# A gated-attention and mixture-of-experts kernel: beginning rearranged, residual on TensorE, routing from the un-normalised x1

### What does this kernel compute?

```python
x = x + attention(layernorm(x))       # rms-normed q, k, v; state_t = exp(g_t)*state_(t-1) + k_t v_t; o = q state
                                      # o rms-normed per head, times silu(x @ Wg), then @ Wo
xf = layernorm(x)                     # rows of the second norm
logits = xf @ w_g.T                   # (2048, 8)
top_logits, top_idx = top_k(logits, 2)
probs = softmax(top_logits)
rank = place of the token in its expert's queue, first choices of all tokens before second choices
buf[expert, rank] = xf   where rank < 640
h = square(relu(buf @ c_fc)); expert_out = h @ c_proj
x = x + sum over the two choices of probs * expert_out[expert, rank]
```

### Which lines change?

The loads of x come in five groups in place of four, with the key and value weights directly behind the first, and each set of weights has a semaphore of its own. The first norms of sequences 0 and 1 are made by VectorE and those of 2 and 3 by GpSimd, into a tile of their own; from sequence 4 on ScalarE makes them as before. The shift of the first norm is made by VectorE for a whole group at once. TensorE adds x to the output projection by a matmul with the identity, and ScalarE copies the sum to x1. The router takes x1 itself: its weights are centred over the channels, which takes the mean out; the logits are then those of the normed row times a positive number per token, so the order of the experts is the same, and the gap of the two best is multiplied by that token's reciprocal deviation ahead of the exponential. In all lists the routing is called one step earlier.

```diff
+GROUPS = ((0, TT), (TT, 2 * TT), (2 * TT, 4 * TT), (4 * TT, 6 * TT), (6 * TT, SEQS * TT))
+EARLY = 4
+WARM_START, WARM = 4, 18
@@ SyncE
             load_x(0)
+            sp.dma_start(wk_s[:, :], wk).then_inc(S["w_kv"], 16)
+            sp.dma_start(wv_s[:, :], wv).then_inc(S["w_kv"], 16)
             load_x(1)
...
@@ GpSimd
+            def norm_early(q):
+                pool.wait_ge(S["ln1_rs"], 6)
+                for n in range(q * TT, (q + 1) * TT):
+                    nc.gpsimd.tensor_scalar(xn_early[:, n, :], xall[:, n, :], ln1_mv[:, n, 0:1], ln1_rstd[:, n:n + 1],
+                                            ALU.subtract, ALU.mult).then_inc(S["xn23_ready"], 1)
             def step(s, b, o):
                 if within(s, SEQS):
                     read_out(s, b, 1)
-                if within(s - 3, SEQS):
-                    dispatch(s - 3, o, 0, 0)
+                if within(s - 2, SEQS):
+                    dispatch(s - 2, b, 0, 1)
                 if within(s, SEQS):
                     read_out(s, b, 2)
-                if within(s - 3, SEQS):
-                    dispatch(s - 3, o, 1, 0)
                 if within(s - 2, SEQS):
-                    dispatch(s - 2, b, 0, 1)
                     dispatch(s - 2, b, 1, 1)
+                    dispatch(s - 2, b, 0, 0)
+                    dispatch(s - 2, b, 1, 0)
+                if s == -1:
+                    norm_early(2)
                 if within(s + 1, SEQS):
                     read_out(s + 1, o, 0)
+                if s == 0:
+                    norm_early(3)
...
@@ ScalarE
+            def keep_x1(q, b):
+                act.wait_ge(S["x1_ps"], q + 1)
+                nc.scalar.copy(x1[:, q * TT:(q + 1) * TT, :], OT[b][:, 0:T].rearrange("p (t c) -> p t c", t=TT)).then_inc(S["x1_ready"], 1)
             def exp_gap(q):
-                act.wait_ge(S["top"], q * 2 + 1)
+                act.wait_ge(S["gap_ready"], q + 1)
+                act.wait_ge(S["ln2"], q * 2 + 2)
                 for t in range(TT):
-                    nc.scalar.activation(e_gap[:, t:t + 1], top[:, t, 0:1], ACT.Exp, bias=top[:, t, 1:2],
-                                         scale=-1.0).then_inc(S["egap"], 1)
+                    nc.scalar.activation(e_gap[:, t:t + 1], gap[:, t:t + 1], ACT.Exp,
+                                         scale=ln2_rstd[:, t:t + 1]).then_inc(S["egap"], 1)
@@ VectorE, ahead of the steps
+            first_stats(0)
+            norm_early(0)
+            first_stats(1)
+            late_setup()
+            norm_early(1)
@@ VectorE, the step (second half)
                     second_stats(s - 1)
...
                     second_mean(s - 1)
+                    best(s - 1)
+                    best_index(s - 1)
+                    gap_of_two(s - 1)
...
                 if within(s + 1, SEQS):
+                    log_norms(s + 1)
                     log_sigmoid(s + 1)
-                    log_norms(s + 1)
                 if within(s - 1, SEQS):
                     second_shift(s - 1)
...
+                    one_hot(s - 1)
+                    add_hot(s - 1)
@@ TensorE
             def project_o(q, b):
...
                 for t in range(TT):
-                    last = nc.tensor.matmul(OT[b][:, t * C:(t + 1) * C], yT[:, t * P:(t + 1) * P], wo_s[:, :], start=True, stop=True)
+                    nc.tensor.matmul(OT[b][:, t * C:(t + 1) * C], ident[:, :], xall[:, q * TT + t, :], start=True, stop=False)
+                    last = nc.tensor.matmul(OT[b][:, t * C:(t + 1) * C], yT[:, t * P:(t + 1) * P], wo_s[:, :], start=False, stop=True)
@@ TensorE, the step
                 if within(s + 1, SEQS):
                     expand_v(s + 1, o, 0)
+                if within(s - 1, SEQS):
+                    transpose_x1(s - 1)
                 if within(s + 2, SEQS):
                     transpose_x(s + 2)
-                if within(s - 2, SEQS):
-                    count(s - 2)
...
                 if within(s + 1, SEQS):
                     expand_v(s + 1, o, 1)
                 if within(s, SEQS):
                     reduce(s, b, 2)
+                if within(s - 1, SEQS):
+                    logits(s - 1)
+                if within(s, SEQS):
                     reduce(s, b, 3)
...
+                if within(s, SEQS):
                     mean_o(s, b)
                 if within(s - 1, SEQS):
+                    count(s - 1)
```

More of the change, by code:

```diff
@@ L218, in _ @@
             load_x(0)
+            sp.dma_start(wk_s[:, :], wk).then_inc(S["w_kv"], 16)
+            sp.dma_start(wv_s[:, :], wv).then_inc(S["w_kv"], 16)
             load_x(1)
-            for dst, src in ((wk_s, wk), (wq_s, wq), (wg_s, wg), (wv_s, wv), (wgt_s, wgt), (wo_s, wo)):
-                sp.dma_start(dst[:, :], src).then_inc(S["weights"], 16)
-            sp.dma_start(router_rows[:, :], w_g).then_inc(S["w_router"], 16)
+            sp.dma_start(wgt_s[:, :], wgt).then_inc(S["w_gates"], 16)
+            sp.dma_start(wq_s[:, :], wq).then_inc(S["w_q"], 16)
+            sp.dma_start(wg_s[:, :], wg).then_inc(S["w_gates"], 16)
             load_x(2)
             load_x(3)
+            sp.dma_start(router_rows[:, :], w_g).then_inc(S["w_router"], 16)
+            sp.dma_start(wo_s[:, :], wo).then_inc(S["w_o"], 16)
+            load_x(4)
             for b in range(2):
@@ L330, in dispatch @@
             def dispatch(q, b, t, c):
-                if t == 0 and c == 1:
+                if t == 0:
                     if q == 0:
@@ L361, in step @@
                     pool.wait_ge(S["filled"], EXPERTS * 16)
-            steps(step, SEQS)
-            dispatch(SEQS - 1, (SEQS - 1) % 2, 0, 0)
-            dispatch(SEQS - 1, (SEQS - 1) % 2, 1, 0)
+            for s in range(-2, SEQS + 1):
+                step(s, s % 2, 1 - s % 2)
+            for c in range(TOP_K):
+                for t in range(TT):
+                    dispatch(SEQS - 1, (SEQS - 1) % 2, t, c)
             pool.wait_ge(S["cleared"], (-(-CLEAR // (ST * C)) + OWN * -(-N // P // ST)) * 16)
@@ L399, in first_norms @@
                 nc.scalar.activation(ln1_rstd[:, part], ln1_log[:, part], ACT.Exp, scale=-0.5).then_inc(S["ln1_rs"], 1)
[L400 to L403, removed]
             def norm_x(q):
-                act.wait_ge(S["ln1_shift"], (q + 1) * TT)
-                if since(q, 1):
+                act.wait_ge(S["ln1_shift"], 1 if q * TT < GROUPS[3][1] else 2)
+                if since(q, EARLY + 1):
                     act.wait_ge(S["xT_ps"], q)
@@ L522, in normed_rows, with copy_x1T @@
                                          scale=ln2_rstd[:, t:t + 1]).then_inc(S["xn2_ready"], 1)
-            def copy_xn2(q):
-                act.wait_ge(S["x2T_ps"], q + 1)
-                nc.scalar.copy(xn2T[:, :], TA[:, T:2 * T]).then_inc(S["x2T_ready"], 1)
+            def copy_x1T(q):
+                act.wait_ge(S["x1T_ps"], q + 1)
+                nc.scalar.copy(x1T[:, :], TA[:, T:2 * T]).then_inc(S["x1T_ready"], 1)
             def exp_gap(q):
-                act.wait_ge(S["top"], q * 2 + 1)
+                act.wait_ge(S["gap_ready"], q + 1)
+                act.wait_ge(S["ln2"], q * 2 + 2)
                 for t in range(TT):
-                    nc.scalar.activation(e_gap[:, t:t + 1], top[:, t, 0:1], ACT.Exp, bias=top[:, t, 1:2],
-                                         scale=-1.0).then_inc(S["egap"], 1)
+                    nc.scalar.activation(e_gap[:, t:t + 1], gap[:, t:t + 1], ACT.Exp,
+                                         scale=ln2_rstd[:, t:t + 1]).then_inc(S["egap"], 1)
             first_norms(0)
             def step(s, b, o):
-                if within(s - 2, SEQS):
-                    exp_gap(s - 2)
                 if within(s + 1, SEQS):
                     gate_abs(s + 1)
-                if within(s + 2, SEQS):
+                if within(s + 2, SEQS) and s + 2 >= EARLY:
                     norm_x(s + 2)
@@ L544, in step @@
                     gate_exp(s + 1)
+                if within(s - 1, SEQS):
+                    keep_x1(s - 1, o)
+                if within(s + 1, SEQS):
                     log_means(s + 1)
@@ L547, in step @@
                 if within(s - 1, SEQS):
+                    copy_x1T(s - 1)
                     log_var(s - 1)
                     norm_x1(s - 1)
-                if within(s + 1, SEQS):
+                if s == -1:
+                    first_norms(2)
+                    norm_kv(0)
+                if within(s, 2):
+                    first_norms(s + 3)
+                if within(s + 2, SEQS):
+                    copy_xn(s + 2, b)
+                if s == -2:
+                    first_norms(1)
+                if s == -1:
+                    decays(0, 0)
+                    sigmoid(0)
+                if within(s, SEQS - 1):
                     norm_kv(s + 1)
@@ L692, in late_setup, with norm_early, first_shift @@
                                             float(HD), None, ALU.mult).then_inc(S["setup"], 1)
+            def norm_early(q):
```

(93 more changed lines are left out.)

88 lines of the change are left out of this document (36 added, 52 removed).

### What does the profiler show before the change?

The page is one execution under the profiler, slowest core; times in us unless marked ns, Lnnn a source line. Parts: engine busy times, 40 slices in busy tenths (PEclk is TensorE's granted clock), DMA queues, the critical chain, the costliest instruction groups (busy, mean ns, idle before and its releaser), DMA issues.

```text
span 225.9 us, 3827 instructions
## 1 busy us (share of the span) xinstructions
PE 183.9 (81%) x1167; PEld 160.8 (71%) x1167; DVE 170.5 (75%) x510; ACT 120.0 (53%) x306; POOL 111.4 (49%) x121
## 2 busy tenths in 40 slices
PE   7739897997979798896964796998999899999300
PEld 5438685886858586784842685998999899999300
DVE  4688898999999999998966503765866857776843
ACT  4667587949679594945355203825426336244100
POOL 8004261526839394875736750053744736547700
PEclk9997999999999999997697589999999999999955
DMA  4899993000000000000001114333625616139667
GB/s 105 237 276 203 290 403 138 0 0 26 13 25 25 15 24 25 24 26 24 12 13 49 50 47 118 105 91 109 186 55 155 178 36 195 36 111 320 207 221 222
DMA packets 27700, 24.82 MB, mean 110 GB/s; under 512 B 2560, under 2 KB 22032, under 8 KB 27680
## 3 DMA queue, kind: packets, MB, share of 16 engines
q1 hardware_dynamic: 24032, 19.30, 30.5%
q0 software_dynamic: 2304, 4.24, 5.7%
q10 hardware_dynamic: 1344, 1.05, 1.4%
HBM read 12.44 MB, written 12.66 MB: 111 GB/s over the span
## 4 chain that ended last, share of the span: by engine, by line
PE 32%; DVE 31%; DMA 11%; ACT 10%; issue 9%; POOL 2%; POOLq 1%; DVEq 0%; SPq 0%; ACTq 0%
PE bank L1276 12%; DVE state L750 10%; PE wide L1247 9%; DMA xe<-slots 6%; DVE wide L737 5%; PE bank L1088 3%; PE bank L1234 2%; DVE qs L758 2%; POOL slots L339 2%; DVE zg_ls L700 2%; DMA own_in<-own 2%; PE bank L1089 2%; DVE v_lo L715 1%; DVE ln_st L783 1%; DVE log_sum L722 1%
## 5 line engine op out<-in xcount | busy, mean ns | idle before, releaser
L375 POOL DMA_INDIRECT pairs<-y,tags x30 | 29.3, 977 | 36.8 <-DVE y L986 31.6
L339 POOL DMA_INDIRECT slots<-rows,slot x32 | 31.8, 992 | 30.3 <-DVE slot L857 19.0
L318 POOL TENSOR_TENSOR qs<-state,qT 128x512 f32<-128x512 f32 x24 | 30.8, 1284 | 29.1 <-DVE state L750 28.3
L750 DVE TENSOR_TENSOR_SCAN state<-decay,wide 128x512 f32<-128x512 f32 x32 | 38.6, 1207 | 0.1
L1276 PE MATMUL bank<-w,h 128*128 128x128 f32 x320 | 37.3, 275 | 0.2 <-DVE h L961 0.2
L1276 PEld LDWEIGHTS bank<-w,h 128*128 128x128 f32 x320 | 36.7, 192 | 0.4 <-DVE h L961 0.4
L1129 PE MATMUL wide<-qs,pick 128*128 128x256 f32 x128 | 32.8, 388 | 0.4 <-DVE qs L758 0.4
L1129 PEld LDWEIGHTS wide<-qs,pick 128*128 128x128 f32 x128 | 24.0, 194 | 6.7 <-issue 3.1
L589 ACT CAST x_hi<-bank 128x384 fp32r<-128x384 f32 (+1 forms) x16 | 6.7, 423 | 36.3 <-PE bank L1234 36.3
L954 DVE TENSOR_TENSOR h<-h_relu 128x640 f32<-128x640 f32 x28 | 23.1, 823 | 3.3 <-ACT h_relu L602 2.9
L1114 PE MATMUL wide<-v_hi,spread 128*128 128x256 f32 x64 | 22.8, 377 | 2.8 <-DVE v_lo L715 2.5
(11 more groups left out here) (151 smaller groups left out, 413.7 us busy)
## 6 DMA issues: line engine op xcount, KB each, us to landing
slots<-empty_rows SPq DMA_DIRECT2D x8, 325.0 KB, 9.0
xe<-slots SPq DMA_DIRECT2D x8, 325.0 KB, 3.3
w<-L_ffn_c_fc SPq DMA_DIRECT2D x8, 256.0 KB, 3.9
w<-L_ffn_c_proj SPq DMA_DIRECT2D x8, 256.0 KB, 3.7
pair_in<-pairs SPq DMA_DIRECT2D x4, 512.0 KB, 5.9
pairs<-zero_rows SPq DMA_DIRECT2D x6, 320.0 KB, 6.8
own<-zero_rows SPq DMA_DIRECT2D x6, 320.0 KB, 7.6
own_in<-own SPq DMA_DIRECT2D x6, 256.0 KB, 3.7
```

The source lines that it names most:

```text
L318: nc.gpsimd.tensor_tensor(qs[:, j % 2, :].rearrange("p (e t) -> p e t", e=2), state[:, j % 2, :].rearrange("p (e t) -> p e t", e=2), qT[:, ...
L339: nc.gpsimd.indirect_dma_start(out=slots, out_offset=bass.IndirectOffsetOnAxis(ap=slot[:, q, t, c:c + 1].bitcast(u32), axis=0), in_=rows[: ...
L375: nc.gpsimd.indirect_dma_start(out=table, out_offset=bass.IndirectOffsetOnAxis(ap=tags[:, b, j, 1:2].bitcast(u32), axis=0), in_=y[:, b, j, ...
L750: nc.vector.tensor_tensor_scan(state[:, j % 2, :], decay[:, b, :], VE[j % 2], 0.0, ALU.mult, ALU.add).then_inc(S["scan_done"], 1)
```

### How fast was the old version?

| | before |
|---|---|
| median of 3 runs | 227.15 us (227.07 to 229.18) |
| profiled execution: its own time / its span | 227.67 us / 225.9 us |
| busy: PE, PEld, DVE, ACT, POOL | 183.9, 160.8, 170.5, 120.0, 111.4 us |
| mean granted clock of TensorE | 0.928 of full speed |

### Did it help?

Change in run time: +3.6%.

| | before | changed |
|---|---|---|
| median (4 runs each, taken together) | 227.94 us (227.07 to 229.18) | 236.52 us (234.96 to 238.45) |
| ratio | | 1.0361, 95% interval 1.0304 to 1.0418 |
| profiled execution: its own time / its span | 227.67 / 225.9 us | 238.45 / 236.5 us |
| busy: PE, DVE, ACT, POOL | 183.9, 170.5, 120.0, 111.4 us | 190.0, 175.0, 118.8, 114.9 us |

The account below looks back on a forecast made before the run. Three stretches decide: ScalarE on the chain at the beginning, VectorE pacing the loop, GpSimd's indirect stores at the end. Gains 3.7 + 0.3 + 2.4 = 6.4 us off 227.15 give 220.8 us, range 218.0 to 224.5.

Parts of the forecast that it names:

- The beginning: Up to sequence 1: norms off ScalarE, split weight semaphore, earlier log-norms; about 1.3, 1.4 and 1 us, together 3.7 us gained.
- The loop: Steady steps, paced by VectorE: residual addition removed, tiny subtraction added, possible wait for logits; 0.3 us gained in all, least certain.
- the wait for logits: In each step, VectorE's top-two search behind expansion and reduction matmuls that wait for the last scan; about half a microsecond.
- The residual: In each loop step, VectorE loses the residual addition of 0.41 us; the copy of x1 goes to ScalarE.
- The end: Final indirect stores: last slots about 2.3 us earlier, only four stores behind them; last ends near 131.1, 2.4 us gained.
- The strongest way to the other side: Logits wait over 1 us in seven steps, decays delayed, beginning yields 1 us: about 229.5 us; slower by over 1% 0.04.

### Why was the prediction wrong?

The forecast was 220.8 us (218.0 to 224.5), faster with a chance of 0.87; measured were 236.52 us against 227.94, ratio 1.0361 (1.0304 to 1.0418). **The main cause is the changed order of VectorE's list, in two places: the top-two search, which needs logits of the same step, stands in front of the log work that the next sequence's first scan needs, and the slot arithmetic stands in front of the output gate that TensorE waits for.** VectorE idled 1.12 us in front of the search in each steady step, and the step (first scan to first scan of neighbouring sequences) grew from 12.90 to 14.67 us. With the log work alone put ahead of the search the kernel took 229.79 us, ratio 1.0069 to the kernel before (1.0027 to 1.0111): 6.7 us of the loss came back, and the step fell by 0.94 us. With the output gate alone put ahead of the slot arithmetic it took 231.19 us, ratio 1.0149 (1.0091 to 1.0207): 5.3 us back, 0.87 us a step. With both, the last sequence's gate put first at the end too, and all of the change's operations kept, it took 225.53 us, ratio 0.9886 (0.9844 to 0.9929): 11.0 us less than the changed kernel.

**The beginning** (forecast 3.7 us gained, of which 2.7 by the first scan) was right as far as it went: the first scan starts 2.97 us earlier, sequence 1's 3.57. But the sum stopped there, and sequence 2's starts only 0.50 us earlier. In that step GpSimd's norms of sequence 3 (1.57 us) stand in front of its product for sequence 0's gate. With the two swapped the step fell from 14.91 to 13.89 us, which explains a third of the 3.07 us given back. Most of the rest is work that now falls into this step, the first search and the statistics of four tiles: VectorE was busy 13.10 us in it, against 11.11 before.

**The loop** (forecast 0.3 us gained) is the step that failed: the five steps from sequence 2 to 7 lost 8.61 us. The sum took 0.41 us off VectorE for the residual and put "about half a microsecond" on the wait for logits. The wait was 1.12 us. To size it, I had looked only at the matmuls behind the last scan. I had not asked when TensorE gets through what its list has in front of them, and that depended on a second move which the sum did not price: the slot arithmetic now stands in front of the output gate. TensorE idled 1.2 us for the gate and was late with projection, means, expansions and reductions, and so with the logits. With the gate alone put first, the wait fell to 0.64 us and the step to 13.80 (0.48 us less wait, and 0.33 us less on a small product that no longer runs beside GpSimd's read-out). The two engines waited for each other in turn, which is why neither was full: VectorE fell from 19.58 to 17.95 us busy in 20.

**The residual** (x added to the output projection, moved from VectorE to TensorE and ScalarE) was priced as 0.41 us gained on VectorE. With it put back there the step became 0.36 us shorter, not longer (14.31 us), since the identity matmuls and the copy on ScalarE lie on the path to the logits. An engine that idles 1.12 us per step gains nothing from less work ahead of its wait. Even with the waits gone, the step is 13.03 us and not under 12.90. Half of the 0.41 us was never there to gain: with the addition the fourth scan starts 2.04 us after the third, without it 1.84, since that scan needs the product in front of it in either case. Where the rest went was not found.

**The end** (forecast 2.4 us gained) gained nothing: 20.06 us from the last scan to the last store before, 20.25 after. It rested on last slots 2.3 us earlier and on only four of eight back-to-back indirect stores left behind them. But in the kernel before, only four of them stand behind the last slots (last slot at 127.78, next store at 128.72, last at 132.57 us): the backlog was gone in time, the next store follows the last slots by 0.94 us in both kernels, and moving it alone could give nothing; all of the gain had to come from earlier slots. The path from the last gate to the last slots did get shorter, 9.09 to 7.59 us. But the gate itself came 1.71 us later after the last scan, 1.37 us of it because its product stood behind the previous sequence's slot arithmetic and its waits (reciprocal ready at 126.75 us, product at 128.12). With VectorE's order put right the stretch from the last scan to the last store was still 19.79 us: the gate came 8.25 us after the last scan's start, behind late reductions. With GpSimd's store no longer in front of a read-out that a scan had already released, the gate came after 6.27 us and the stretch fell to 18.58 us, and the kernel to 223.28 us, ratio 0.9804 (0.9720 to 0.9887), an interval that overlaps the one without that move.

**The strongest way to the other side** was named rightly: a wait of over 1 us in each step for logits. It was given 229.5 us and a chance of 0.04 for slower. Both were too low because only one new wait was counted, when the late gate made TensorE wait as well and so fed it.

### What carries over to other kernels?

When a consumer is moved into the same step as its producer, put it behind the independent work in its engine's list, and follow the other engine's list up to the producer: what starts that list late counts too. Relieving the busiest engine pays only if it is not about to wait; look for the next idle time on it first. A queue of back-to-back stores holds the end only if stores of earlier data are still in front when the last data arrive: compare that time with the next store's start.

### What did the runs show of the hardware?

A VectorE product of 128x2 elements with both inputs in SBUF took 0.50 us at the median of eight when it fell into GpSimd's read-out of 1.28 us, ending with it (88.35 and 88.34 us), and 0.18 us with the output gate put ahead of the slot arithmetic, where it began as that read-out was about to end. From the views of that line, changed kernel and then the kernel with that one order changed (duration min/median/max in ns):

```profile
L887 DVE TENSOR_TENSOR rows<-e_gap,rows x8: 152/502/557, 43.7 to 135.7; 128x2 f32<-128x2 f32 x8
```

```profile
L887 DVE TENSOR_TENSOR rows<-e_gap,rows x8: 151/176/228, 43.9 to 131.3; 128x2 f32<-128x2 f32 x8
```

The Trainium skill, "SBUF — State Buffer", section "Who interferes with whom", says that a VectorE instruction with two SBUF inputs contends with a GpSimd instruction that reads SBUF, and that the loser is blocked until the other ends. The trace agrees, and shows that it holds for a tiny operation: the 0.33 us here are paid once a step.

The cast that builds `spread` took 0.69 us before, with GpSimd idle, and 1.62 us in the changed kernel, where it starts at 1.59 us while GpSimd fills constants. The same section says that copies and casts can enter modes that take the shared pair. No run isolates this one.

In the last step TensorE's granted clock fell to its lower level (0.50, which is 1.2 of 2.4 GHz) at a different place in each kernel. With the three VectorE orders put right, TensorE idled 1.51 us at 110.7 to 112.2 us; the granted clock was 0.97 in 112 to 114 us and 0.50 in 114 to 116, and four reduction matmuls took 1.74 us. With the waiting store put behind the read-out as well, TensorE idled 0.91 us there, the clock was 1.00 in 112 to 116 us and the same four took 1.11 us. But in that kernel the clock had been 0.60 in 104 to 108 us, where the other had 1.00, although TensorE idled 1.49 us right before in both; and in 118 to 120 us it was 0.50 against 1.00. So these traces do not tie a fall to one gap, and how much of the 1.21 us gained at the end is the clock was not isolated.
